# Another order of routing steps, gates, norms and transposes in the first three expert groups of a gated cross-attention and MoE kernel

**Profiler page.** The page is one execution under the profiler, slowest core; times in us unless marked ns, Lnnn a source line. Parts: engine busy times, 40 slices in busy tenths (PEclk is TensorE's granted clock), DMA queues, the critical chain, the costliest instruction groups (busy, mean ns, idle before and its releaser), DMA issues.

```text
span 908.7 us, 36376 instructions
## 1 busy us (share of the span) xinstructions
PE 853.5 (94%) x16188; PEld 631.2 (69%) x16188; DVE 621.7 (68%) x1191; ACT 585.0 (64%) x792; POOL 595.5 (66%) x878
## 2 busy tenths in 40 slices
PE   4899999999999999999999794999899999999997
PEld 3567777777776777777765363777678767877876
DVE  6656666666666766666665583687878887887765
ACT  3756666566665666666656493775577757777774
POOL 6656675575675665666685566899868886886110
PEclk9999999999999999999999898999999999999999
DMA  8112212212212112212011000010101010000000
GB/s 296 35 37 71 71 38 71 72 37 72 71 38 71 60 49 72 71 38 72 4 49 48 1 3 1 1 48 1 48 1 48 1 47 3 1 0 2 12 11 21
DMA packets 10355, 38.41 MB, mean 42 GB/s; under 512 B 1112, under 2 KB 4824, under 8 KB 9184
## 3 DMA queue, kind: packets, MB, share of 16 engines
q1 hardware_dynamic: 9776, 35.39, 11.7%
q10 hardware_dynamic: 432, 0.81, 0.3%
HBM read 35.28 MB, written 0.92 MB: 40 GB/s over the span
## 4 chain that ended last, share of the span: by engine, by line
PE 73%; DVE 16%; ACT 5%; issue 3%; POOL 2%; DMA 1%; SPq 0%; DVEq 0%; ACTq 0%; POOLq 0%
PE psum L1279 62%; PE psum L1386 7%; DVE part_max L944 4%; DVE q_region L1184 3%; PE psum L1363 3%; ACT q_region L848 3%; ACT q_region L853 2%; DVE y_tm L1204 1%; DMA x_tm<-in_x 1%; DVE stats L905 1%; DVE neg L951 1%; DVE neg_max L949 1%; DVE larger L1141 0%; PE psum L1634 0%; PE psum L1301 0%
## 5 line engine op out<-in xcount | busy, mean ns | idle before, releaser
L944 DVE TENSOR_REDUCE part_max<-psum 112x2 f32<-112x1000 f32 x192 | 230.4, 1200 | 131.9 <-PE psum L1279 131.9
L848 ACT ACTIVATE q_region<-psum,b_fold 128x448 f32<-128x448 f32 x256 | 145.9, 633 | 77.8 <-PE psum L1279 76.5
L422 POOL TENSOR_TENSOR q_region<-q_region,ones 128x500 f16<-128x500 f32 x96 | 97.9, 1020 | 145.5 <-ACT q_region L666 145.5
L1184 DVE TENSOR_TENSOR q_region<-q_region 128x1792 f16<-128x1792 f32 x64 | 135.0, 2110 | 84.2 <-ACT q_region L853 84.0
L733 ACT ACTIVATE q_region<-psum 125x1792 f32<-125x1792 f32 x96 | 159.6, 1663 | 46.9 <-PE psum L1279 46.9
L1279 PE MATMUL psum<-q_region 128*112 128x128 f16 (+2 forms) x1920 | 168.5, 246 | 0.0
L1279 PEld LDWEIGHTS psum<-q_region 128*112 128x112 f16 (+1 forms) x1920 | 128.3, 124 | 31.3 <-issue 0.8
L853 ACT CAST q_region<-q_region 128x1792 f16<-128x1792 f32 x64 | 107.9, 1686 | 2.0
L1279 PEld LDWEIGHTS psum<-q,q_region 32*125 32x125 f32 x3072 | 105.1, 184 | 0.2
L1279 PE MATMUL psum<-q,q_region 32*125 32x112 f32 x3072 | 104.5, 268 | 0.0
L1386 PE MATMUL psum<-q_region 125*32 125x56 f32 x6144 | 102.6, 215 | 0.0
(11 more groups left out here) (185 smaller groups left out, 1652.7 us busy)
## 6 DMA issues: line engine op xcount, KB each, us to landing
t<-in_ctx_t SPq DMA_DIRECT2D x32, 750.0 KB, 4.4
w_raw<-in_w SPq DMA_DIRECT2D x8, 1024.0 KB, 5.1
x_tm<-in_x SPq DMA_DIRECT2D x4, 224.0 KB, 6.7
out<-x_tm SPq DMA_DIRECT2D x4, 224.0 KB, 2.5
squares_s<-in_squares ACTq DMA_DIRECT2D x1, 576.0 KB, 4.8
dense_s<-in_dense SPq DMA_DIRECT2D x1, 512.0 KB, 11.2
rows_s<-in_rows ACTq DMA_DIRECT2D x1, 201.0 KB, 7.3
b_raw<-in_b SPq DMA_DIRECT2D x8, 2.0 KB
```

The lines of the kernel that those rows point to most:

```text
L422: T(k16[par][:, keys], k32[par][:, keys], ones32[:, 0:1].to_broadcast([P, KW]), mul).then_inc(k16_done, 1)
L848: nc.scalar.activation(h32[par][:, q, :], bank[q][:, 0:CW], ACT.Gelu, scale=1.0 / WS, bias=b1_fold[l % 2][:, k:k + 1]).then_inc(gelu_done, 1)
L944: V.tensor_reduce(out=part_max[0:PAIR, st:st + 2, r], in_=psum[0:PAIR, 5:7, 0:KW], axis=AX.X, op=ALU.max).then_inc(max_read, 1)
L1184: V.tensor_tensor(h_lo[par], h32[par], h_hi[par], sub).then_inc(hlo_done, 1)
```

**Timings so far.**

| | before |
|---|---|
| median of 3 runs, us | 909.45 (908.18 to 911.12) |
| profiled execution, us | 910.44 |
| its span, us | 908.7 |
| PE busy | 853.5 us (94%) |
| VectorE busy | 621.7 us (68%) |
| ScalarE busy | 585.0 us (64%) |
| GpSimd busy | 595.5 us (66%) |
| share of the chain that ended last | PE 73%, DVE 16%, ACT 5%, issue 3%, POOL 2%, DMA 1% |

**Computes.**

```python
x = x + tanh(g_xattn[0]) * xattn_block(layernorm(x), ctx)   # attention, dense, third norm
x0 = layernorm(x)                                           # the "outer" norm
for l in range(4):                                          # _moe_layer
    logits = x0 @ rw[l] + rb[l];  probs = softmax(logits)
    vals, idx = top_k(probs, 2);  vals = vals / vals.sum(-1)
    xhat = (x0 - mean(x0)) * rsqrt(var(x0) + 1e-5)
    xe = xhat * g[l, e] + b[l, e]                           # for each expert e
    y[e] = gelu(xe @ w1[l, e] + b1[l, e]) @ w2[l, e] + b2[l, e]
    x0 = sum over e of comb[e] * (x0 + y[e])                # comb: vals of the two best, else 0
x = x + tanh(g_ffn[0]) * x0
```

**Patch.** No instruction is added or taken away; steps of the engines' lists change places. On GpSimd the gaps and weights of chunk set 1 and the scale of the third outer norm move ahead, and in the second group the gaps come before the routing steps of the next layer. ScalarE makes the outer norms of chunk sets 0, 2 and 3, a gate and splits at other units; VectorE makes residuals, statistics, comparisons and splits at other units; TensorE makes transposes and logits one unit earlier or later.

```diff
@@ -592,15 +592,15 @@
             scale(LN_OUTER, 1)
             scale(LN_THREE, 2)
             first_routing(1)
+            scale(LN_OUTER, 2)
             gaps(0)
             scale(LN_THREE, 3)
             weigh_experts(0, 0)
-            scale(LN_OUTER, 2)
+            first_routing(2)
+            gaps(1)
             scale(LN_OUTER, 3)
-            first_routing(2)
+            weigh_experts(1, 1)
             first_routing(3)
-            gaps(1)
-            weigh_experts(1, 1)
 
             def pieces(l, k0, k1):
 
@@ -617,7 +617,7 @@
                     cuts = (3, 4, 6) if g == 2 else (6, 7, 8)
                 else:
                     cuts = 2 * g, 2 * g + 1, 2 * g + 2
-                first = l == 0 and g < 3
+                first = l == 0 and g == 2
                 if r is not None and not first:
                     gaps(r[0])
                 if f is not None:
@@ -819,10 +819,10 @@
             dense_hidden(2, 0)
             second_norm(CHUNKS - 1)
             dense_hidden(2, 1)
-            outer_norm(0)
             dense_hidden(2, 2)
             second_gained(CHUNKS - 1, LAST_BANK)
             dense_hidden(2, 3)
+            outer_norm(0)
             dense_hidden(3, 0)
             third_norm(1)
             for q in range(1, FT):
@@ -862,24 +862,24 @@
                         if e == 1:
                             gate(0)
                             split_xt(1, 1)
+                            outer_norm(2)
                             third_norm(CHUNKS - 1)
-                        if e == 2:
-                            outer_norm(2)
-                        if e == 3:
-                            outer_norm(CHUNKS - 1)
                     if second:
                         if e == 0:
                             gate(1)
                             split_xt(2, 2)
-                        if e == 2:
-                            split_xt(CHUNKS - 1, CHUNKS - 1)
+                            outer_norm(CHUNKS - 1)
                         if e == 3:
                             gate(2)
-                    if l == 0 and g == 2 and e == 3:
-                        gate(3)
+                            split_xt(CHUNKS - 1, CHUNKS - 1)
+                    if l == 0 and g == 2:
+                        if e == 1:
+                            split_xt(CHUNKS, 0)
+                        if e == 3:
+                            gate(3)
                     if e == 1 and r is not None and not (l == 0 and g < 3):
                         gate(r[0])
-                    if e == 3 and f is not None and not start:
+                    if e == 3 and f is not None and not start and not second:
                         split_xt(f[0], f[2])
 
             for l in range(LAYERS):
@@ -1167,12 +1167,12 @@
             outer_residual(0)
             third_variances(1)
             routing_statistics(0)
+            outer_residual(1)
             dense_residual(2)
-            outer_residual(1)
             third_variances(2)
             split_xt(0, 0)
+            dense_residual(3)
             routing_statistics(1)
-            dense_residual(3)
             compare_experts(0)
             rank_experts(0)
             third_variances(3)
@@ -1218,6 +1218,7 @@
                 for e in range(EXPERTS):
                     if g == 0 and 0 < l < LAYERS - 1 and e == 3:
                         fold_b1(l + 1, 6, TP * CT)
+                    third = l == 0 and g == 2
                     if start and e == 0:
                         copy_b1(1, 7)
                     if start and e == 2:
@@ -1226,17 +1227,23 @@
                     if second and e == 2:
                         compare_experts(2)
                         rank_experts(2)
-                    if second and e == 3:
-                        split_xt(CHUNKS - 1, CHUNKS - 1)
-                    if l == 0 and g == 2 and e == 1:
+                    if third and e == 1:
                         compare_experts(CHUNKS - 1)
                         rank_experts(CHUNKS - 1)
+                    if third and e == 3:
+                        compare_experts(CHUNKS)
                     low_parts(l, g, e)
                     if start and e == 1:
                         split_xt(1, 1)
                         fold_b1(1, 7)
+                    if second and e == 0:
+                        routing_statistics(CHUNKS - 1)
                     if second and e == 1:
                         split_xt(2, 2)
+                    if third and e == 0:
+                        split_xt(CHUNKS - 1, CHUNKS - 1)
+                    if third and e == 2:
+                        split_xt(CHUNKS, 0)
                     if e:
                         accumulate(l, g, e - 1)
                     elif not start:
@@ -1246,22 +1253,19 @@
                             finish(g - 1)
                         elif not second:
                             e_statistics(f[0], lambda i: y_grp[0:TP, i, :])
-                        if p is not None:
+                        if p is not None and not third:
                             split_xt(p[0], p[2])
-                    if second and e == 1:
+                    if second and e == 2:
                         e_statistics(f[0], lambda i: y_grp[0:TP, i, :])
                     if g == 0 and 0 < l < LAYERS - 1 and e == 1:
                         copy_b1(l + 1, 6)
-                    if start:
-                        if e == 1:
-                            outer_residual(CHUNKS - 1)
-                        if e == 2:
-                            routing_statistics(2)
-                        if e == 3:
-                            routing_statistics(CHUNKS - 1)
+                    if start and e == 1:
+                        routing_statistics(2)
+                    if start and e == 2:
+                        outer_residual(CHUNKS - 1)
                     if l == 0 and g >= 2 and e == 3:
                         output_bias(g)
-                    if e == 2 and p is not None:
+                    if e == 2 and p is not None and not third:
                         compare_experts(p[0])
                     if e == 3 and p is not None:
                         rank_experts(p[0])
@@ -1720,14 +1724,18 @@
                         transposes_e(1, 1)
                     if second and e == 2:
                         logits(2, 0, 2)
-                    if l == 0 and is_int(g, 2) and e == 1:
+                    third = l == 0 and is_int(g, 2)
+                    if third and e == 1:
                         logits(CHUNKS - 1, 0, CHUNKS - 1)
+                        transposes_e(CHUNKS, 0)
+                    if third and e == 3:
+                        logits(*p)
                     if is_int(g, 0) and l < LAYERS - 1 and e == (3 if l else 2):
 
                         pe.wait_ge(b1_done, l + 2)
                     if start and e == 2:
                         logits(1, 0, 1)
-                    if e == 2 and p is not None:
+                    if e == 2 and p is not None and not third:
                         logits(*p)
                     if is_int(g, 0) and e == 1:
                         pe.wait_ge(b2_ready, l + 1)
@@ -1740,11 +1748,11 @@
                         output(l, g, e - 1)
                     elif not start:
                         output(l - 1 if is_int(g, 0) else l, CHUNKS - 1 if is_int(g, 0) else g - 1, EXPERTS - 1)
-                    if second and e == 0:
+                    if start and e == 3:
                         transposes_e(2, 2)
-                    if second and e == 1:
+                    if second and e == 2:
                         transposes_e(CHUNKS - 1, CHUNKS - 1)
-                    if e == 3 and f is not None and not start:
+                    if e == 3 and f is not None and not start and not second:
                         transposes_e(f[0], f[2])
                     if is_int(g, 0) and l < LAYERS - 1:
                         if e == (1 if l else 0):
```

**Forecast.** TensorE was taken to set the pace of the expert stage, except at one hole. Gains of 12.3 + 1.6 + 1.75 = 15.6 us less about 2.5 us gave net 13 us: 896.5 us, range 890 to 904.

**After the run.** Change in run time: -1.0%.

The changed kernel takes 900.75 us (median of 6 runs, 897.92 to 904.14) against 910.09 us (median of 6, 908.18 to 913.13) for the kernel before on the same chip: ratio 0.9897, 95% interval 0.987 to 0.9925, about 9.3 us faster.

What follows compares the result with a forecast made beforehand.

Steps and rivals of the forecast that it cites:

- its sum: Whole kernel: upper sum 12.3 + 1.6 + 1.75 = 15.6 us, about 2.5 us given back, net 13 us.
- a hole of order: Second expert group, 550 to 570 us: TensorE idle 12.3 us from instruction order, not work; about 1.6 us more from low clock.
- I give back about 2.5 us: Loss set against the 15.6 us: GpSimd busy around the hole, TensorE at chunk set 2's transposes, VectorE at last outer norm.
- its way to slower: Routing steps arrive a unit late, three chunk sets each wait some 6 us, outweighing the hole: about 913 us; slower 0.06.
- The places where it looked for the cost: First group: TensorE meets chunk set 2's transposes; VectorE waits for last outer norm before an accumulation; within about 2.5 us.
- The dense end: End of dense stage: TensorE waits 1.75 us for a dense residual behind chunk set 1's statistics; the two change places.

**Why the prediction was right, and where its sum was off.**

The forecast was 896.5 us, in a range of 890 to 904; 900.75 us was measured. Direction and cause held, the gain came out at 9.3 us and not 13 (10.9 us in the expert and dense stretches of the two profiled executions). Stretches are given below in units (one expert on one chunk set), each ended by a cast of ScalarE, and are taken from one profiled execution of each kernel.

**The main cause: a hole of order in the second expert group.** The forecast said that TensorE stood idle for 12.3 us, and lost 1.6 us of clock behind it, because the gate of chunk set 1 waited on GpSimd behind the routing of sets 2 and 3. That is what the runs show. With the gaps of chunk set 1 put ahead of the routing of set 3, and the routing of set 2 taken one unit forward, and nothing else, the kernel takes 0.9911 of the time before, about 8.1 us less; the whole change gives 0.9897, which is not to be told from it. TensorE's wait for the split of chunk set 2 falls from 11.0 to 0.3 us in that run. The four units around the hole take 14.4 us less in the whole change, where the forecast had 13.9. In one link the forecast was loose: the low split that TensorE waited for is made by VectorE, not by ScalarE. ScalarE's late gate held up its next GELUs and their cast (ended at 565.50 us), and VectorE's low part and the split stood behind that cast (split ended at 568.16, TensorE went on at 568.30).

**It takes both parts.** The forecast named both but did not say what either alone would be worth. With the gaps alone in front the kernel took 0.9945 of the time; the gap still waited 5.0 us, and TensorE then 4.7 us for the routing of chunk set 3. With the routing forward alone it took 0.9984; the gate still waited 5.4 us, and TensorE 5.8 us for the split. In the four units around the hole the two alone took off 4.8 and 5.9 us and both together 12.2, so the gains roughly add there. Either alone leaves TensorE a wait of 4.7 or 5.8 us, and both together close it. The routing of set 2 began 7.9 us earlier with the forward move alone, where the forecast had 7.

**The step that failed: "I give back about 2.5 us".** The whole change loses 2.7 us in units 2 to 5 and 5.1 us in units 10 to 15, 7.8 us together. The second amount was not in the forecast. Counted from the last exponential of the attention, TensorE is some 16 us earlier at the end of unit 9, while GpSimd has hardly any idle time to shorten: in the kernel before already it was busy for 23.7 of the 25 us between 575 and 600 us, with the weight pieces of the second group and the routing. There, the routing of chunk set 5 (the second one on its way into layer 2) ended at 601.6 us, and TensorE asked for its result only at 603.9. Now TensorE asks at 587.4, and the routing, ready to begin at 574.5 us, begins behind two weight pieces at 584.59 and ends at 592.8, so TensorE waits 5.4 us. With two of the three weight pieces moved into later groups the kernel took 0.9855 of the time before, and units 10 to 15 fell from 42.68 to 37.67 us, as in the kernel before (37.58). That this is GpSimd's lateness and not once more a gate in the wrong place is shown by a kernel with the gaps ahead of the routing in the third group: its gate waited for nothing, the next instruction of ScalarE waited 8.30 us instead, and the time was 901.69 us. The forecast did name routing steps that come too late as its way to slower, with three waits of some 6 us; one such wait came, and it did not outweigh the closed hole.

**The places where it looked for the cost.** The forecast expected TensorE to wait at the transposes of chunk set 2 and VectorE at the last outer norm. Neither cost anything: TensorE began those transposes at 541.43 us without a wait, and VectorE's accumulations wait for no norm. What units 2 to 5 lost is elsewhere. VectorE has residuals and statistics ahead of the first unit's low part; since that unit now ends earlier, the low part begins 2.2 us after ScalarE's cast (523.74 and 521.52 us; before, at once), and TensorE waits for it (timeline of PE, after):

```profile
525.90 0.23 PE L1283 MATMUL psum<-b_parts,ones_w 128*112 128x128 f16 x1 [2.10 <-DVE q_region L1184]
```

The kernel before waited 0.84 us there. VectorE's low parts of two units then follow each other directly and hold up GpSimd (last section), so that ScalarE waits 3.65 us for the gap of chunk set 0. With the three swaps at the end of the dense stage alone the same two waits are 2.13 and 2.75 us, and these units lose 2.0 us. So most of this loss can come with the earlier start itself; what the scale added on GpSimd costs beyond it was not tried by itself.

**The dense end** was put at 1.75 us, the wait for a dense residual. That wait did fall to 0.21 us, in each of the four profiled kernels with these swaps. The forecast left out two others: a wait of 3.2 us for the dense layer's last input, which ScalarE made behind an outer norm, is gone in all four, and one of 3.6 us for the routing behind that norm has come in all four. From the last exponential to the first unit the profiles with these swaps show 41.1 to 42.0 us, those without 42.7 to 45.7, a difference of 0.7 to 4.6 us; but with the swaps alone the following units took 2.0 us longer and the kernel 0.9975 of the time (0.9949 to 1.0001). How much of the final time is due to them is not settled: the granted clock in this stretch differs from execution to execution as well. The shortest stretch without the swaps, 42.7 us, is that of the kernel with the gaps and the routing moved and nothing else, where TensorE was granted 0.66 between 505 and 510 us; in the kernel before, with 45.2 us, it was 0.50.

**What to carry to other kernels.**

When a pacing engine is idle because of another engine's order, follow the list behind the first wait: move one item on paper, and ask what the next instruction waits for. Here either of two items alone gave 5.0 and 1.5 us, by the ratios, and left TensorE a wait of 4.7 or 5.8 us; both gave 8.1 and closed it.
A hole also hides the lateness of other engines, which catch up in it. Before counting a closed hole as gain, look at whichever engine has hardly any idle time right behind it (here GpSimd, busy for 23.7 of 25 us): its work may have to be spread anew, as with the two weight pieces here.
A stretch that starts earlier can lose the gain at once, when another engine has steps of its own ahead of the first instruction that is asked for: of the 3.2 us that the first unit came earlier with the dense swaps alone, the next four units took back 2.0.

**What the runs showed of the hardware.**

A GpSimd instruction of 0.20 us took 3.35 us in the changed kernel, as long as VectorE's two subtractions of 128 x 1792 ran over it (timelines of POOL, DVE and ACT):

```profile
524.40 3.35 POOL L403 TENSOR_TENSOR ln_shift<-ln_neg,ln_scale 112x4 f32<-112x4 f32 x1
```

```profile
523.74 3.94 DVE L1184 TENSOR_TENSOR q_region<-q_region 128x1792 f16<-128x1792 f32 x2
```

```profile
528.99 0.20 ACT L801 ACTIVATE gap<-gap 112x4 f32<-112x4 f32 x1 [3.65 <-POOL gap L569]
```

GpSimd's instruction ends at 527.75, 0.07 us behind VectorE's second one, and the gap, five short instructions later, is what ScalarE waits for. The kernel with the swaps at the dense end alone has no scale in this place; there another instruction of GpSimd met the same pair (timelines of POOL and DVE):

```profile
526.63 3.89 POOL L568 TENSOR_TENSOR halves<-halves 112x8 f32<-112x8 f32 x1
```

```profile
526.52 3.94 DVE L1184 TENSOR_TENSOR q_region<-q_region 128x1792 f16<-128x1792 f32 x2
```

It took 3.89 us instead of 0.20 and ended 0.06 us behind the pair. The weight pieces show the same: in two of the three of the second group, one line of 128 x 512 took 2.61 and 2.47 us where it took 0.69 in the first, and VectorE's subtraction ran from 576.47 to 578.48 and from 580.81 to 582.83 us in them. The Trainium skill says in "SBUF — State Buffer", section "Who interferes with whom", that a VectorE instruction with two inputs in SBUF contends with a GpSimd instruction that reads SBUF, and in its summary for kernel authors that the second one to issue is blocked until the first finishes. These rows agree: the delay ends with the VectorE instruction (in the weight pieces 0.56 us before the end of GpSimd's, which takes 0.69 by itself), and GpSimd did not get in between two that follow each other directly. So where on GpSimd's list a short instruction stands also decides whether it meets such a subtraction: a scale of 1.2 us took 4.4 us here (523.31 to 527.75).

The attention, whose code is the same in all eight kernels, and the end of the dense stage are not constant either: the last exponential ended between 480.3 and 485.7 us in the eight profiles, and the granted clock between 505 and 510 us was 0.50 (the lower of its two levels, 1.2 of 2.4 GHz, throughout) before and 0.66 in the kernel with the gaps and the routing moved and nothing else, each time after a stretch in which TensorE had been busy for only 1.7 to 1.8 of 5 us. One execution's span is therefore no measure of a change of a few microseconds; the stretches and the medians are.
